# Attention output turned inside the last value chunk, dispatch turned ahead of the slot products, splits moved in a three-block layer

### Which function is being tuned?

```
x = x + softmax(LN(x) @ ctx.T * D**-0.5, masked) @ ctx @ W.T + b      # 512 queries, 8192 keys, D = 512
x = x + attention(LN(x))                  # 16 heads, causal, decayed
z = rmsnorm(LN(x)) ; s = rmsnorm(slot_embeds)      # 8 experts x 256 slots
logits   = z @ s.T                                  # 512 x 2048
dispatch = softmax(logits, over tokens); combine = softmax(logits, over slots)
slots = dispatch.T @ z
out   = x + combine @ (gelu(slots @ w1 + b1) @ w2 + b2)
```

### What was edited?

The last value chunk: `run_sum` is reduced after its second row instead of its third, the rows `o` 0 and 1 are turned between the third and the fourth row's products, and VectorE keeps each row as it comes. The splits of the slot embeddings (`slots_turned_low`), three in a row after the last chunk before, are spread over the last chunks. The scaling of the query weights moves from GpSimd to ScalarE. The logit tile 3 (left half) runs behind the turns of `xn`. In the slot stage each `turn_disp` stands ahead of the slot products of its step; the tokens' maxima are turned at the second step, and stay in PSUM. The combine splits of pieces 2 to 7 go from ScalarE and GpSimd to VectorE, spread over the expert chunks. The first split of `w2` and the turn of the core's own rows move up into the steps.

```diff
-FIRST_SHIFT, FIRST_EXP, FIRST_HIGH = 2, 3, 8
+FIRST_SHIFT, FIRST_EXP, FIRST_HIGH = 3, 4, 9
+LOW_AT = {1: 2, 2: 3, 5: 4, 9: 5, 13: 6, 17: 7}
 # GpSimd
-            nc.gpsimd.tensor_scalar(raw[u], raw[u], UP, None, ALU.mult).then_inc(wq_scaled, 1)
-            for p in range(2, PIECES_OF_ROWS):
-                rows_low(p)
 # ScalarE
-            for t in range(QT):
+            nc.scalar.activation(raw[u], raw[u], ACT.Copy, scale=UP).then_inc(wq_scaled, 1)
+            for t in range(3):
                 turn_hi("o", t, oT[0])
             hi_part(N_WQ)
+            turn_hi("o", 3, oT[0])
...
-            for s in range(8, 12):
+            logit_tile(8)
+            hi_part(N_EXP + 1)
+            for s in range(9, 12):
                 logit_tile(s)
-            hi_part(N_EXP + 1)
             for c in range(DC):
+                disp_high(1, c)
                 slots_high(0, c)
-                disp_high(1, c)
...
             for k, (g, c) in enumerate(STEPS):
-                slots_high(g, c)
                 if g + 1 < MC:
                     disp_high(g + 1, c)
+                slots_high(g, c)
+                if k == 1:
+                    second_high(0)
                 if 0 <= k - FIRST_EXP < PIECES_OF_ROWS:
                     combine_exp(k - FIRST_EXP)
-                if k >= FIRST_HIGH:
+                if 0 <= k - FIRST_HIGH < 2:
                     combine_high(k - FIRST_HIGH)
...
             hi_part(N_EXP + 2)
-            second_high(0)
 # VectorE
-                if j == KC - 1:
-                    for i in range(3):
-                        slots_turned_low(i)
+                if 12 <= j < 15:
+                    slots_turned_low(j - 12)
...
-            for q in range(QT):                  # keep the rows o, then turn_lo of 0, 1, 2
+            def keep_row(q):
...
             for t in range(3):
-                turn_lo("o", t, oT)
+                keep_row(t)
+                if t:
+                    turn_lo("o", t - 1, oT)
+            keep_row(3)
+            turn_lo("o", 2, oT)
...
             def combine_low(p):
+                if p >= 2:
+                    dve.wait_ge(comb_exp, p + 1)
+                    nc.vector.tensor_copy(comb_16[0][:, 2 * p:2 * p + 2, :], rows_piece(p)).then_inc(comb_hi, 1)
...
             for k, (g, c) in enumerate(STEPS):
-                slots_low(g, c)
-                if k == 0:
-                    reduce_token_maxima()
                 if g + 1 < MC:
                     disp_low(g + 1, c)
+                slots_low(g, c)
                 if k == 1:
-                    keep_token_rows()
+                    reduce_token_maxima()
+                if k == 2:
+                    second_low(0)
...
             lo_part(N_EXP + 2)
-            second_low(0)
...
+                if i in LOW_AT:
+                    combine_low(LOW_AT[i])
 # TensorE
-                    if j == KC - 1 and q == QT - 2:
+                    if j == KC - 1 and q == 1:
                         ...                      # run_sum reduced, stat_mm
+                    if j == KC - 1 and q == 2:
+                        turn("o", 0)
+                        turn("o", 1)
...
-            for s in range(4):
+            for s in range(3):
                 logits(s, left)
             turn("xn", 2)
             turn("xn", 3)
+            logits(3, left)
...
             for c in range(DC):
+                turn_disp(1, c)
                 slot_products(0, c)
-                turn_disp(1, c)
...
             for k, (g, c) in enumerate(STEPS):
+                if g + 1 < MC:
+                    turn_disp(g + 1, c)
+                if k == 1:
+                    turn_token_maxima()
...
                 slot_products(g, c)
-                if k == 0:
-                    turn_token_maxima()
-                if g + 1 < MC:
-                    turn_disp(g + 1, c)
+                if k == 5:
+                    ...                          # own rows turned
```

More of the change, by code:

```diff
@@ L136, in program @@
         rows_2 = sb("rows_2", [P, 2, 512], F32)
-        token_max, token_rows = [rows_2[:, u, :] for u in range(2)]
+        token_max = rows_2[:, 0, :]
         decay_blocks = rows_2[:, :, :].rearrange("p a n -> p (a n)")[:, 0:6 * P]
@@ L326, in program @@
         token_col = sem("token_col")
-        token_rows_ready = sem("token_rows_ready")
         comb_shift = sem("comb_shift")
@@ L330, in program @@
         comb_hi = sem("comb_hi")
-        comb_lo0 = sem("comb_lo0")
         comb_lo = sem("comb_lo")
@@ L500, in _ @@
             u = chunk_buffer(N_WQ)
-            pool.wait_ge(raw_loaded[u], 16 * chunk_use(N_WQ))
-            nc.gpsimd.tensor_scalar(raw[u], raw[u], UP, None, ALU.mult).then_inc(wq_scaled, 1)
             pool.wait_ge(split_hi, N_WQ + 1)
@@ L637, in _ @@
                     exponentials(j + 1)
-            for t in range(QT):
+            u = chunk_buffer(N_WQ)
+            act.wait_ge(raw_loaded[u], 16 * chunk_use(N_WQ))
+            nc.scalar.activation(raw[u], raw[u], ACT.Copy, scale=UP).then_inc(wq_scaled, 1)
+            for t in range(3):
                 turn_hi("o", t, oT[0])
             hi_part(N_WQ)
+            turn_hi("o", 3, oT[0])
             square_root(halves[0])
@@ L769, in _ @@
             disp_high(0, 3)
-            for s in range(8, 12):
+            logit_tile(8)
+            hi_part(N_EXP + 1)
+            for s in range(9, 12):
                 logit_tile(s)
-            hi_part(N_EXP + 1)
             for c in range(DC):
+                disp_high(1, c)
                 slots_high(0, c)
-                disp_high(1, c)
             for s in range(12, 16):
                 logit_tile(s)
-            for k, (g, c) in enumerate(STEPS):
-                slots_high(g, c)
-                if g + 1 < MC:
-                    disp_high(g + 1, c)
-                if 0 <= k - FIRST_EXP < PIECES_OF_ROWS:
-                    combine_exp(k - FIRST_EXP)
-                if k >= FIRST_HIGH:
-                    combine_high(k - FIRST_HIGH)
             def second_high(e):
@@ L793, in second_high @@
                                      scale=UP).then_inc(second_hi, 1)
+            act.wait_ge(logit_mm, ST)
+            for k, (g, c) in enumerate(STEPS):
+                if g + 1 < MC:
+                    disp_high(g + 1, c)
+                slots_high(g, c)
+                if k == 1:
+                    second_high(0)
+                if 0 <= k - FIRST_EXP < PIECES_OF_ROWS:
+                    combine_exp(k - FIRST_EXP)
+                if 0 <= k - FIRST_HIGH < 2:
+                    combine_high(k - FIRST_HIGH)
             def hidden(i):
@@ L800, in hidden @@
                 if i < 2:
-                    act.wait_ge(comb_lo0, 1)
+                    act.wait_ge(comb_lo, 2)
                     act.wait_ge(sums_step, 3)
@@ L845, in _ @@
                     hi_part(N_EXP + i + 3)
-                if len(STEPS) - FIRST_HIGH + i < PIECES_OF_ROWS:
-                    combine_high(len(STEPS) - FIRST_HIGH + i)
                 if hc == HC - 1 and e + 1 < E:
@@ L1230, in reduce_token_maxima, with second_low @@
                 dve.wait_ge(token_mm, 1)
-                nc.vector.tensor_reduce(row_max[:, :], psum[:, 5, :].rearrange("p (a n) -> p a n", a=QT),
+                nc.vector.tensor_reduce(row_max[:, :], psum[:, 0, :].rearrange("p (a n) -> p a n", a=QT),
                                         AX.X, ALU.max).then_inc(token_col, 1)
[L1234 to L1238, removed]
             def combine_shift(p):
-                nc.vector.tensor_tensor(rows_piece(p), rows_piece(p), token_rows.unsqueeze(1).broadcast_to([P, 2, 512]),
+                if p == 0:
+                    dve.wait_ge(token_mm, 2)
+                    dve.wait_ge(logit_kept, ST)
+                nc.vector.tensor_tensor(rows_piece(p), rows_piece(p), psum[:, 1, :].unsqueeze(1).broadcast_to([P, 2, 512]),
                                         ALU.subtract).then_inc(comb_shift, 1)
             def combine_low(p):
+                if p >= 2:
+                    dve.wait_ge(comb_exp, p + 1)
+                    nc.vector.tensor_copy(comb_16[0][:, 2 * p:2 * p + 2, :], rows_piece(p)).then_inc(comb_hi, 1)
                 dve.wait_ge(comb_hi, p + 1)
[L1246 to L1249, removed]
+                nc.vector.tensor_tensor(comb_16[1][:, 2 * p:2 * p + 2, :], rows_piece(p),
+                                        comb_16[0][:, 2 * p:2 * p + 2, :], ALU.subtract).then_inc(comb_lo, 1)
+            def second_low(e):
+                dve.wait_ge(second_hi, e + 1)
+                nc.vector.scalar_tensor_tensor(second_16[e % 2][1].rearrange("p a n -> p (a n)"), second_raw, UP,
+                                               second_16[e % 2][0].rearrange("p a n -> p (a n)"),
+                                               ALU.mult, ALU.subtract).then_inc(second_lo, 1)
             for s in range(4):
@@ L1276, in _ @@
                 invert_sum(s)
+                if s == 9:
```

(52 more changed lines are left out.)

### What does the profiler show before the change?

How to read it: one execution, slowest core, us unless ns; L and a number is a source line. 1 busy time by engine, 2 the same in 40 slices (tenths; PEclk the granted TensorE clock), 3 DMA queues, 4 the chain that set the end, 5 groups by cost and what they waited for, 6 DMA issues and landing times.

```text
span 895.7 us, 12677 instructions; the slowest of 8 cores (869.4 to 895.7 us)
## 1 busy us (share of the span) xinstructions
PE 848.4 (95%) x5242; PEld 513.5 (57%) x5242; DVE 608.4 (68%) x674; ACT 457.1 (51%) x622; POOL 226.4 (25%) x123
## 2 busy tenths in 40 slices
PE   4999999989999999989999889998799999999997
PEld 3544444434444444446467655444587888888886
DVE  5877777787567757687599677657965645545562
ACT  3111211155545776524489626545966566565682
POOL 0000000048556645810067402116931000000000
PEclk9999999988888888988888688999988888888999
DMA  5423222217254345223720000102066257247430
GB/s 163 156 111 124 95 94 95 94 58 200 95 187 141 101 155 168 94 76 110 178 90 2 1 1 1 48 1 94 16 221 218 78 176 235 85 152 235 119 118 12
DMA packets 18200, 98.49 MB, mean 110 GB/s; under 512 B 2400, under 2 KB 2912, under 8 KB 7776
## 3 DMA queue, kind: packets, MB, share of 16 engines
q1 hardware_dynamic: 18144, 97.69, 33.6%
HBM read 93.23 MB, written 0.26 MB: 104 GB/s over the span
## 4 chain that ended last, share of the span: by engine, by line
PE 83%; DVE 9%; ACT 4%; issue 2%; DMA 1%; SPq 0%; DVEq 0%; ACTq 0%
PE psum L1373 26%; PE psum L1374 26%; PE psum L1375 26%; ACT A L678 1%; PE psum L1557 1%; DVE wlo L865 1%; PE psum L1398 1%; DVE A L1089 1%; DMA raw<-in_ctx_stream 1%; PE psum L1745 1%; DVE S L998 1%; PE psum L1622 1%; PE psum L1542 1%; DVE S L1306 0%; DVE S L1241 0%
## 5 line engine op out<-in xcount | busy, mean ns | idle before, releaser
L550 ACT ACTIVATE whi<-raw 128x2048 f16<-128x2048 f32 x52 | 99.2, 1907 | 230.1 <-PE psum L1375 198.7
L497 POOL TENSOR_TENSOR run_sum<-run_sum,S 128x512 f32<-128x512 f32 x64 | 117.9, 1842 | 256.5 <-ACT S L590 190.5
L865 DVE SCALAR_TENSOR_TENSOR wlo<-raw,whi 128x2048 f16<-128x2048 f32 x51 | 120.5, 2363 | 66.6 <-ACT whi L550 66.6
L1373 PE MATMUL psum<-whi,A 128*128 128x512 f16 x288 | 123.4, 428 | 2.4 <-DVE A L975 2.1
L1374 PE MATMUL psum<-wlo,A 128*128 128x512 f16 x288 | 123.6, 429 | 0.0
L1375 PE MATMUL psum<-whi,A 128*128 128x512 f16 x288 | 123.2, 428 | 0.0
L1373 PE MATMUL psum<-A,whi 128*128 128x512 f16 (+1 forms) x272 | 100.5, 370 | 4.7 <-DVE wlo L904 4.7
L1374 PE MATMUL psum<-A,whi 128*128 128x512 f16 (+1 forms) x272 | 100.5, 370 | 0.0
L1375 PE MATMUL psum<-A,wlo 128*128 128x512 f16 (+1 forms) x272 | 100.5, 369 | 0.0
L1373 PE MATMUL psum<-S,whi 128*128 128x256 f16 (+1 forms) x304 | 91.8, 302 | 2.0 <-DVE S L895 2.0
L1314 DVE SCALAR_TENSOR_TENSOR S<-S 128x1024 f16<-128x1024 f32 (+1 forms) x33 | 42.6, 1289 | 73.6 <-ACT S L822 69.4
(11 more groups left out here) (186 smaller groups left out, 1558.9 us busy)
## 6 DMA issues: line engine op xcount, KB each, us to landing
raw<-in_ctx_stream SPq DMA_DIRECT2D x32, 1024.0 KB, 6.0
raw<-in_first_stream SPq DMA_DIRECT2D x16, 1024.0 KB, 11.5
A<-in_first_stream SPq DMA_DIRECT2D x16, 1024.0 KB, 16.0
S<-in_second_stream SPq DMA_DIRECT2D x8, 1024.0 KB, 6.9
raw<-in_square_stream SPq DMA_DIRECT2D x5, 1024.0 KB, 5.9
S<-in_slot_embeds SPq DMA_DIRECT2D x4, 1024.0 KB, 9.4
S<-in_slot_turned SPq DMA_DIRECT2D x4, 1024.0 KB, 9.6
S<-A SPq DMA_DIRECT2D x32, 128.0 KB, 2.3
```

Of the source, the lines that this page charges most:

```text
L497: nc.gpsimd.tensor_tensor(run_sum[:, :], run_sum[:, :], S[:, tile, :], ALU.add).then_inc(sum_kept, 1)
L550: nc.scalar.activation(flat(w[u][0]), raw[u], ACT.Copy, scale=1.0 if n == N_WQ else UP).then_inc(split_hi, 1)
L865: nc.vector.scalar_tensor_tensor(flat(w[u][1]), raw[u], UP, flat(w[u][0]), ALU.mult, ALU.subtract).then_inc(split_lo, 1)
L1373: nc.tensor.matmul(out_, lhs[0], rhs[0], start=start, stop=False)
```

### How long did it take before?

| | before |
|---|---|
| time, median of 3 runs | 899.14 us (898.91 to 899.88) |
| time of the profiled execution | 897.6 us |
| its span, slowest core (7) | 895.7 us |
| spans of the cores 0 to 7 | 889.6, 889.2, 869.4, 870.6, 895.3, 895.6, 894.9, 895.7 us |
| mean granted TensorE clock of the cores 0 to 7 | 0.889, 0.890, 0.919, 0.920, 0.888, 0.888, 0.888, 0.888 |
| TensorE busy | 848.4 us (95%) |
| VectorE, ScalarE, GpSimd busy | 608.4, 457.1, 226.4 us |

### What did the forecast say?

TensorE, busy 95% of the span, was taken as the bound; three terms of about 6 us each, 18 us, less about 1 us for new waits, took 899 to 882 us. Predicted 881 us, range 855 to 888.

### What happened to the run time?

The kernel now needs 3.7% less time.

| | before | after |
|---|---|---|
| time, median of 4 runs | 899.2 us (898.91 to 899.88) | 866.4 us (866.01 to 866.75) |
| ratio, 95% interval | | 0.9632 [0.9613, 0.9651] |
| span of the profiled execution, slowest core | 895.7 us (core 7) | 864.0 us (core 0) |
| TensorE busy in it | 848.4 us | 824.1 us |
| span less busy | 47.3 us | 39.9 us |

What follows compares the result with a forecast made beforehand.

Steps and rivals of the forecast that it cites:

- End of the value chunks, forecast 6 us: Last value chunk: spread embedding splits and inside turns remove TensorE's 3.2 us wait, clock returns 1.3, earlier query-weight split 1 to 2.
- Slot stage and start of the experts, forecast 6 and 6 us: Slot stage: split waits of 3.5 and 1.4 us fall behind slot products; experts: 4.7 us wait goes, clock gives 1 more.
- If no core enters the third once its gap is closed: Start of the experts: without its idle, no core enters the third low-clock stretch; about 853 us, chance 0.2.
- Slower by a further low stretch (907 us): Gapless slot stage: a further low-clock stretch, with embedding splits holding up last chunks, costs 25 us; slower given 0.04.

### Why the prediction held in its range, and what missed

The measured 866.4 us lies in the range of 855 to 888 us, but 15 us below the likeliest case of 881 us, and did not come about by the sum given for it, which took 17 us of waits off the time before.

- **Main cause.** On the slowest core the kernel before ran at a granted clock of 0.81 (between the levels of 1.2 and 2.4 GHz) in three stretches, 196-358, 398-560 and 656-818 us; the changed kernel in two, 196-358 and 504-664 us. A stretch costs a busy TensorE about 25 us: cores 7 and 3 of one execution of the kernel before, with three and two of them, ended at 895.7 and 870.6 us. That is 25.1 of the 31.7 us in span; the remaining 6.6 us are what is left of the waits taken away, 2.2 us from the end of the value chunks and 4.4 us from the slot stage and the start of the experts (below).
- **Which part did it.** With the part at the end of the value chunks alone (embedding splits spread out, rows `o` turned inside the last chunk) the kernel took 870.5 us, where the kernel before took 897.8 us. TensorE's idle of 3.2 us at 386 us is gone, and the second stretch opens not at 398 but at 504 us, behind the attention heads, and lies over the slot stage and the start of the experts. Both places at which the kernel before opened its third, 588 and 656 us, are then inside the second. That is not the whole of it: in one execution of the changed kernel cores 2, 3, 6 and 7 had no second stretch at all, passed both places at full clock, and opened none. Across the 17 executions of the four kernels with this part (the changed kernel, this part alone, and the changed kernel with an idle put in at either of two places) no core had a third stretch (lowest mean clock 0.917); in the 17 executions of the kernel before whose cores were recorded, at least one pair of cores had one every time (0.884 to 0.891). The slot stage's part alone, with the end of the value chunks as before, reached 863.5 us without a third stretch in three executions, but took 888.9 and 941.6 us in the other two.
- **End of the value chunks, forecast 6 us.** The mechanism was right: the wait of 3.2 us is gone, the clock behind it is 1.00 instead of 0.68, and the layer norm's 128x2 operation, which took 2.24 us beside GpSimd's weight split, takes 0.17 us. The first attention head starts 10.4 us earlier (440.0 to 429.6 us), part of it because TensorE is at 1.00 and not at 0.81 from 398 us on. But little of that lasts: with equal numbers of stretches this part is worth 870.6 - 868.4 = 2.2 us, because the 0.81 moved from the heads, which take 55.5 us at full clock and 57.5 us at 0.81 (first to last score matmul), to the slot stage, where TensorE has little to wait for.
- **Slot stage and start of the experts, forecast 6 and 6 us.** On the slowest core the waits for the dispatch splits (3.5 us), the first slot split (1.4 us) and the split ahead of the experts (4.7 us) are gone, and a wait for the token maxima of 1.5 us is new. On a core at full clock the first of them is not gone: core 2 of the changed kernel still waited 5.3 us for dispatch splits. At full clock both together were worth 9.2 us (870.6 against 861.4 us on cores with the same stretches), behind the 0.81 of the changed kernel 4.4 us (868.4 against 864.0 us, without and with them). The mechanism was right in the main; 12 us were counted, and the slowest core, at 0.81 there, had less to gain.
- **The step that failed: the sum kept all three low stretches.** "If no core enters the third once its gap is closed, the time is about 853 us. I give that 0.2." Two stretches on the slowest core were the outcome in every execution, and with two the time is 866.4 and not 853 us. Its own terms, 899 less 17 and 25 us, would have made 857 us; the other 9 us are terms that were too large together. The reason offered was wrong too. The idle ahead of the experts was taken for what opens the third stretch. With that idle alone closed (the first split of `w2` moved up in the kernel before), cores 4 to 7 had no third stretch in four of five executions, but a pair of the cores 0 to 3 had one every time, opened at 588 us in the profiled one with only a wait of 1.4 us near it, over 11 us earlier and with no half clock behind it, and the kernel still took 891.0 us. And an idle of 12.2 us put into the experts at full clock, one of 4.5 us put back at that very place, and one of 5.9 us there with only the end of the value chunks changed, opened none.
- **Slower by a further low stretch (907 us):** it did not come; the slot stage of the slowest core was at 0.81 as part of the second stretch. Without the part at the end of the value chunks it did come: two of five executions had a third stretch, and on another chip, with 4.5 us of idle put back ahead of the products with `w2`, seven of seven (892.5 us, the low clock from 586 us).

What stays open is what opens a stretch. The runs show that an idle, with the half clock behind it, came ahead of most of them (near 190, 390, 494 and 650 us) and that it is not enough: after the change all eight cores idled near 494 us and fell to the half clock, four of them (0, 1, 4 and 5) went to 0.81 at 504 us, and the other four did not, though they idled again near 512 and 542 us. A long idle was not there ahead of every stretch either: near 588 us the last wait was of 1.4 to 1.6 us, 11 to 12 us earlier, and the clock had not fallen behind it. What comes nearest to a rule is the idle of 3.2 us at the end of the value chunks: on all 32 cores of the four profiled executions that had it 0.81 began 8 to 10 us after it ended, and on none of the 32 cores of the other four did 0.81 begin between 360 and 502 us. Which cores go tells something: the cores 0 and 1, 2 and 3, 4 and 5, 6 and 7 always went together. Why the part at the end of the value chunks keeps the third away, rather than only moving the second, was not tried apart: its idle was not put back alone, and its 12 executions with a recorded chip were all made on one chip, not on the one where another kernel had a third stretch in seven of seven.

### What carries over to other kernels?

Split a gain into idle time that went and matmuls that ran faster (span less busy, and busy): here 7.4 and 24.3 us, which already says that a list of waits is not the explanation. Before pricing a wait in a kernel bound by TensorE, lay the granted clock over the stages, count the stretches of every core, and compare cores or kernels with the same count. A reduced clock costs little in a stage in which TensorE waits for others (here 2.0 us over the attention heads) and its full share in one in which it does not, so moving a stretch can be worth, or cost, more than the change that moved it.

### What did the runs show of the hardware?

- The granted clock took a third value, 0.81, beside 1.00 and 0.50, in stretches that ended 158 to 163 us after they began, whatever TensorE did in them: one at 586-748 us, one at 505-667 us with 5.0 us of idle inside. They ended while TensorE was fully busy (at 358 us), and full clock then held for up to 200 us of dense matmuls (664 to 864 us). The Trainium skill, "TensorE: Matmul & The Clock Gate", Part 1, tells of a peak-current limiter that takes a whole die to 13/16 of 2.4 GHz when three of its cores run dense matmuls, and holds it while the load lasts. The value agrees (81.2%), the extent does not: with all eight cores busy, cores 0 and 1 were at 0.81 and cores 2 and 3 of the same die at 1.00 from 504 us on, the stretches ended under load, and at the start all eight cores ran at 1.00 from 14 to 186 us, each busy for at least 169 of these 172 us. Here the measurement decides.
- Behind idles of 3.2, 4.5, 4.7 and 12.2 us the clock stood at 0.50, the level of 1.2 GHz, for some us of matmuls, and then rose to what it had been before the idle. Where a stretch followed, the clock was first back at 1.00 for some us (core 7 of the kernel before: 1.00 from 394 to 396 us, 0.81 from 398 us).
- Two parts of a change that gave 27 and 34 us alone gave 33 us together, on the slowest of eight cores (the 34 us in three of five executions). A time that is the largest of eight hides such steps until each core's span and clock are read.
